# A mixture-of-experts layer moved from dense passes over all tokens to sorted pairs in 39 blocks

## The edit

The expert layer of layer 0 goes the way of layer 1. `place`, `sparse` and `combine` take a layer number, and layer 0 uses the same 39 blocks, rings and DRAM scratch. What layer 0 has of its own:

- ScalarE does all the copies of a block (turned columns, result rows) beside four silu operations of 128 columns, since VectorE is given the capacity search.
- The search of 8 rounds starts when the rows of the blocks are known. Its counting matmul follows every second block on TensorE.
- The gates, spread to 16 partitions for each expert as before, are turned (32 passes) and copied by ScalarE ahead of the first block.
- After block 30 the final gates are turned back to token-major by 16 matmuls of 8 columns; the two gates of each token are picked with the masks.
- The first bias is looked up for each block on VectorE; the second is added by four matmuls of 512 columns with the gates ahead of the last turning.

The diff, cut to its core (removed functions stand above in full; the changed semaphore counts of `place` and of the layer-1 blocks are left out):

```diff
...
+            def spread_gates():
+                pe.wait_ge(wide_ready, 1)
+                pe.wait_ge(tok_copied, NC)
+                for t in range(TILES):
+
+                    i = mm(psum[:, t // TPC, (t % TPC) * 128:(t % TPC + 1) * 128],
+                           ln_xc[:, t * 128:(t + 1) * 128], mat("ident"), start=True, stop=True)
+                i.then_inc(rep_ps, 1)
...
+            def sparse(layer):
+                past = layer * BLOCKS
...
+                def count_round(rnd):
+                    pe.wait_ge(thr_step, rnd * 5 + 4)
+                    mm(psum[:, 3, 0:1], mat("group"), thr_f["keep"][:], start=True, stop=True).then_inc(thr_counted, 1)
+
+                def gates_turned():
+                    pe.wait_ge(gates_final, 1)
+                    for t in range(TILES):
+                        j = mm(psum[:, 3, t * NE:(t + 1) * NE], gate_valid[:, t * 128:(t + 1) * 128], placing("first"),
+                               start=True, stop=True)
+                    j.then_inc(gates_back, 1)
+
+                pe.wait_ge(tok_copied, NC * layer + NC)
+                pe.wait_ge(rows_ready, layer + 1)
+                if layer == 0:
+                    pe.wait_ge(rep_ready, 1)
                 turn(0)
                 turn(1)
...
                     if i + 1 < BLOCKS:
                         up(i + 1)
                     down(i)
+                    if layer == 0 and i % 2 and i // 2 < ROUNDS:
+                        count_round(i // 2)
+                    if layer == 0 and i == GATES_TURNED:
+                        gates_turned()
+                if layer == 0:
+                    pe.wait_ge(gates_ready, 2)
+                    for c in range(NC):
+                        mm(psum[:, c, :], mat("b2_rows"), chunk(gate_valid, c), start=True, stop=False, skip_group_check=True)
                 for t in range(TILES):
-                    pe.wait_ge(y_summed, t + 1)
+                    pe.wait_ge(y_summed, TILES * layer + t + 1)
                     mm(psum[:, t // TPC, t % TPC * 128:(t % TPC + 1) * 128], y_sum[:, t, :], mat("ident"),
-                       start=True, stop=True).then_inc(turned_ps, 1)
+                       start=layer == 1, stop=True, skip_group_check=True).then_inc(turned_ps, 1)
...
-            experts()
+            place(0)
+            spread_gates()
+            sparse(0)
...
-            def experts():
...
+            def spread_gates():
+                act.wait_ge(rep_ps, 1)
+                f(gates_rep[:], banks(0, 4), ACT.Identity).then_inc(rep_ready, 1)
+
+            def hidden(n):
+                act.wait_ge(hidden_ps, n + 1)
+                if n >= 2:
+                    act.wait_ge(rows_ps, n - 1)
+
+            def silu_blocks():
+
+                def columns(i):
+                    act.wait_ge(turned_ps, i + 1)
+                    if i >= COL_RING:
+                        act.wait_ge(hidden_ps, i - COL_RING + 1)
+                    f(x_cols[:, i % COL_RING, :], psum[:, 4 + i % 2, 0:128], ACT.Identity).then_inc(cols_ready, 1)
+
+                def rows(i):
+                    k = i % OT_RING
+                    act.wait_ge(rows_ps, i + 1)
+                    if i >= OT_RING:
+                        act.wait_ge(put[k], 16 * (i // OT_RING))
+                    f(o_rows[:, k, :], psum[:, 6 + i % 2, 0:128], ACT.Identity).then_inc(o_rows_ready, 1)
+
+                columns(0)
+                columns(1)
+                act.wait_ge(bias_ready, 1)
                 for i in range(BLOCKS):
-                    act.wait_ge(hidden_ps, i + 1)
-                    if i >= 2:
-                        act.wait_ge(rows_ps, i - 1)
-                    f(hid[:, i % 2].rearrange("p h s -> p (h s)"), psum[:, i % 3, :], ACT.Gelu).then_inc(hidden_ready, 1)
-                act.wait_ge(place_ready, 5)
+                    hidden(i)
+                    for hc in range(HC):
+                        j = f(hid[:, i % 2, hc, :], psum[:, i % 3, hc * 128:(hc + 1) * 128], ACT.Silu, bias=block_b1[:, i, hc:hc + 1])
+                    j.then_inc(hidden_ready, 1)
+                    if i:
+                        rows(i - 1)
+                    if i + 2 < BLOCKS:
+                        columns(i + 2)
+                rows(BLOCKS - 1)
...
+            def weigh(layer):
+                act.wait_ge(gates_ready, 2 * layer + 2)
                 for t in range(TILES):
                     if t % TPC == 0:
-                        act.wait_ge(chunk_in[t // TPC], 48)
+                        act.wait_ge(chunk_in[t // TPC], 48 + 32 * layer)
                     f(y_sum[:, t, :], y_in[:, 0, t, :], ACT.Identity, scale=pair_gate[0][:, t:t + 1]).then_inc(y_first, 1)
...
-            def experts():
...
+            sparse(0)
...
+                if layer == 0:
+                    dve.wait_ge(router_loaded, 48)
+                    v.tensor_copy(tri_b[:], placing("earlier")).then_inc(place_ready, 1)
+                    v.memset(ones_b[:], 1.0).then_inc(place_ready, 1)
+                    dve.wait_ge(logits_ready, 1)
+                    step(v.tensor_tensor(rt["logit"][:], logits, each(router_b), ALU.add))
+                else:
+                    dve.wait_ge(logits_ready, 2)
+                    step(v.tensor_copy(rt["logit"][:], logits))
                 step(v.tensor_reduce(rs["max"][:], rt["logit"][:], AX.X, ALU.max))
                 v.tensor_tensor(rt["logit"][:], rt["logit"][:], wide(rs["max"]), ALU.subtract).then_inc(shifted_ready, 1)
-                dve.wait_ge(exp_ready, 1)
...
+                dve.wait_ge(exp_ready, layer + 1)
                 step(v.tensor_reduce(rs["sum"][:], rt["prob"][:], AX.X, ALU.add))
                 step(v.reciprocal(rs["inv"][:], rs["sum"][:]))
                 step(v.tensor_tensor(rt["prob"][:], rt["prob"][:], wide(rs["inv"]), ALU.mult))
                 v.tensor_tensor(either[:].rearrange("p e t -> p t e"), masks[:, 0], masks[:, 1], ALU.add).then_inc(place_ready, 1)
 
 
-                step(v.tensor_tensor(rs["sum"][:], rs["top1"][:], rs["top2"][:], ALU.add))
-                step(v.reciprocal(rs["inv"][:], rs["sum"][:]))
-                v.tensor_tensor(pair_gate[0][:], rs["top1"][:], rs["inv"][:], ALU.mult).then_inc(place_ready, 1)
-                v.tensor_tensor(pair_gate[1][:], rs["top2"][:], rs["inv"][:], ALU.mult).then_inc(place_ready, 1)
-
-                dve.wait_ge(count_ps, 2)
+                if layer:
+                    step(v.tensor_tensor(rs["sum"][:], rs["top1"][:], rs["top2"][:], ALU.add))
+                    step(v.reciprocal(rs["inv"][:], rs["sum"][:]))
+                    v.tensor_tensor(pair_gate[0][:], rs["top1"][:], rs["inv"][:], ALU.mult).then_inc(gates_ready, 1)
+                    v.tensor_tensor(pair_gate[1][:], rs["top2"][:], rs["inv"][:], ALU.mult).then_inc(gates_ready, 1)
+
+                dve.wait_ge(count_ps, 3 * layer + 2)
                 totals, ranks = (psum[:, b, 0:TILES * NE].rearrange("p (e t) -> p e t", e=NE) for b in (5, 6))
                 step(v.tensor_tensor_scan(running[:].rearrange("p e t -> p (e t)"), placing("no_reset"), psum[:, 5, 0:TILES * NE],
                                           0.0, ALU.mult, ALU.add))
                 step(v.tensor_scalar(block_i[:], slot_i[:], 7, None, ALU.logical_shift_right))
                 step(v.tensor_copy(lane_b[:], lane_i[:]))
                 step(v.tensor_copy(block_b[:], block_i[:]))
-                dve.wait_ge(pool_made, 6)
+                dve.wait_ge(pool_made, WIDES[layer])
                 v.tensor_tensor(lane_hot[:], lane_b[:].unsqueeze(1).to_broadcast([128, 128, PAIRS]), lane_wide[:],
                                 ALU.is_equal).then_inc(place_ready, 1)
                 step(v.tensor_tensor(block_hot[:], block_b[:].unsqueeze(1).to_broadcast([128, BLOCKS, PAIRS]), block_wide[:],
                 v.tensor_tensor(block_val[:, 1], block_hot[:], pair_no[:].unsqueeze(1).to_broadcast([128, BLOCKS, PAIRS]),
                                 ALU.mult).then_inc(place_ready, 1)
 
-                dve.wait_ge(count_ps, 3)
+                if layer == 0:
+                    step(v.tensor_tensor(rt["eq"][:], masks[:, 0], masks[:, 1], ALU.add))
+                    step(v.tensor_tensor(rt["gate"][:], rt["eq"][:], rt["prob"][:], ALU.mult))
+                    v.tensor_copy(gate_wide, rt["gate"][:].unsqueeze(3).to_broadcast([128, TILES, NE, REP])).then_inc(wide_ready, 1)
...
+            def block_biases():
+                step(v.tensor_tensor(block_of[:], tile_expert[:].unsqueeze(2).to_broadcast([128, BLOCKS, NE]),
+                                     placing("expert").unsqueeze(1).to_broadcast([128, BLOCKS, NE]), ALU.is_equal))
+                step(v.tensor_tensor(b1_of[:], block_of[:].unsqueeze(2).to_broadcast([128, BLOCKS, HC, NE]),
+                                     placing("b1").rearrange("p (h e) -> p h e", e=NE).unsqueeze(1).to_broadcast([128, BLOCKS, HC, NE]), ALU.mult))
```

(155 more changed lines are left out.)

286 lines of the change are left out of this document (70 added, 216 removed).

## What the kernel has to compute

```python
cap = int(math.ceil(CF * N / E))          # 308 places per expert, N = 2048, E = 8
probs = jax.nn.softmax(x @ Wr + br, axis=-1)
gates, ids = jax.lax.top_k(probs, 2)
order = jnp.lexsort((-flat_g, flat_ids))  # by expert, and by falling gate within one
...
valid = rank < cap                        # an expert keeps its 308 largest gates
...
h = jax.nn.silu(jnp.einsum('ecd,edh->ech', xg, W1) + b1[:, None, :])
out = jnp.einsum('ech,ehd->ecd', h, W2) + b2[:, None, :]
gated = out * disp_g.reshape(E, cap, 1)
y = jnp.zeros((N, Dm), x.dtype).at[disp_tok].add(gated.reshape(E * cap, Dm))
```

```python
top_w = top_w / jnp.sum(top_w, axis=-1, keepdims=True)
h = jax.nn.gelu(jnp.einsum('nc,ech->enh', xf, w1), approximate=False)
y = jnp.einsum('enh,ehc->enc', h, w2)
out = jnp.einsum('ne,enc->nc', comb, y)
```

## Where the time went without the edit

| what | value |
|---|---|
| median of 3 runs | 1396.14 us (1392.11 to 1396.33) |
| the profiled execution's own time | 1398.73 us |
| its span | 1396.9 us |
| TensorE matmul busy | 1263.5 us (90%) |
| VectorE busy | 957.5 us (69%) |
| ScalarE busy | 762.1 us (55%) |
| GpSimd busy | 260.5 us (19%) |
| mean granted TensorE clock | 0.925 of full speed |

### One profiled run, no edit

One profiled execution on the slowest core, in us unless ns is written; L12 is line 12 of the kernel. 1 busy time (PEld: TensorE's weight loads), 2 busy tenths in 40 slices (PEclk: granted clock), 3 DMA queues, 4 the chain that ended last, 5 costly groups with the idle time before them and its releaser, 6 DMA issues.

```text
span 1396.9 us, 19660 instructions
## 1 busy us (share of the span) xinstructions
PE 1263.5 (90%) x7288; PEld 547.5 (39%) x7288; DVE 957.5 (69%) x1541; ACT 762.1 (55%) x936; POOL 260.5 (19%) x253
## 2 busy tenths in 40 slices
PE   7667689999999879999999999999999999785886
PEld 5322255444443431333333333333233332284885
DVE  2599954731112579999999999999999992234223
ACT  2743334443333410678777777777777778431222
POOL 0088800021112430000000000000000000003773
PEclk9979978999999865899999999999999999856998
DMA  2065500032110141000000011101001100004886
GB/s 88 24 192 192 187 0 0 16 138 76 59 46 0 75 141 52 1 29 30 29 24 12 24 29 30 29 29 29 11 20 29 29 4 3 3 16 133 264 247 198
DMA packets 45322, 88.64 MB, mean 63 GB/s; under 512 B 10264, under 2 KB 18328, under 8 KB 43816
## 3 DMA queue, kind: packets, MB, share of 16 engines
q1 hardware_dynamic: 42384, 80.94, 18.3%
q0 software_dynamic: 2496, 5.12, 1.3%
q10 hardware_dynamic: 352, 1.38, 0.3%
HBM read 77.97 MB, written 9.14 MB: 62 GB/s over the span
## 4 chain that ended last, share of the span: by engine, by line
PE 73%; DVE 11%; issue 6%; DMA 4%; POOL 3%; ACT 3%; SPq 0%; DVEq 0%; POOLq 0%; ACTq 0%
PE psum L902 17%; PE psum L893 15%; PE psum L880 12%; PE psum L785 8%; PE psum L800 8%; DVE tile_max L1867 3%; DMA x_got<-xtok_dram,get_row 2%; PE psum L678 2%; PE psum L658 1%; DVE ssm_h L1552 1%; PE psum L669 1%; PE psum L876 1%; ACT probs L1214 1%; POOL y_dram L1409 1%; PE psum L992 1%
## 5 line engine op out<-in xcount | busy, mean ns | idle before, releaser
L1867 DVE TENSOR_REDUCE tile_max<-psum 128x1 f32<-128x512 f32 x1024 | 636.8, 683 | 15.9 <-PE psum L876 9.1
L1214 ACT ACTIVATE probs<-psum 128x1024 f32<-128x1024 f32 x512 | 496.4, 1021 | 137.5 <-PE psum L893 136.4
L880 PE MATMUL psum<-k_stack,q_stack 64*128 64x512 bf16 x1014 | 357.4, 398 | 1.9 <-DVE tile_max L1867 1.7
L893 PE MATMUL psum<-q_stack,k_stack 64*128 64x512 bf16 x1024 | 285.1, 381 | 1.3 <-ACT probs L1214 0.7
L902 PE MATMUL psum<-probs,v_head 128*32 128x512 f32 x2048 | 272.8, 605 | 0.6 <-ACT probs L1214 0.6
L880 PEld LDWEIGHTS psum<-k_stack,q_stack 64*128 64x128 bf16 x1014 | 92.3, 94 | 304.3 <-DVE tile_max L1867 256.8
L1144 ACT ACTIVATE hidden<-psum,b1s 128x512 f32<-128x512 f32 x128 | 87.3, 688 | 116.5 <-PE psum L785 115.8
L893 PE MATMUL psum<-q_stack,k_ext 64*128 64x512 bf16 x512 | 145.7, 380 | 0.0
L893 PE MATMUL psum<-q_stack,ln_xc 64*128 64x512 bf16 x512 | 136.8, 376 | 0.0
L1380 POOL TENSOR_TENSOR max_parts<-row_max,no_shift 128x8 bf16<-128x8 f32 x32 | 6.4, 201 | 636.0 <-DVE row_max L1860 636.0
L785 PE MATMUL psum<-normT,w1s 128*128 128x512 f32 x256 | 117.9, 603 | 2.5 <-ACT hidden L1144 1.4
(11 more groups left out here) (271 smaller groups left out, 1274.8 us busy)
## 6 DMA issues: line engine op xcount, KB each, us to landing
ssm_b<-bc_dram SPq DMA_DIRECT2D x32, 512.0 KB, 4.3
w1r<-w SPq DMA_DIRECT2D x39, 256.0 KB
w2r<-w SPq DMA_DIRECT2D x39, 256.0 KB
gate_bc<-gates_dram SPq DMA_DIRECT2D x8, 1024.0 KB, 5.3
k_stack<-k_dram SPq DMA_DIRECT2D x60, 96.0 KB
q_stack<-q_dram SPq DMA_DIRECT2D x32, 96.0 KB
bc_p<-bc_dram SPq DMA_DIRECT2D x5, 512.0 KB, 5.6
w1s<-w SPq DMA_DIRECT2D x8, 256.0 KB, 2.7
```

Of the source, the lines that this page charges most:

```text
L880: mm(bank, q_stack[side_rows(side), u, 0, at:at + 128], k_stack[side_rows(side), u, c * C:(c + 1) * C], start=True, stop=True).then_inc(s1 ...
L893: return mm(psum[:, 2 * slot + side, :], k[side_rows(side), kt * 128:(kt + 1) * 128], q_stack[side_rows(side), u, part, at:at + C], start= ...
L1214: f(probs[:, kt % 4, hf * HALF:(hf + 1) * HALF], banks(2 * slot, 2), ACT.Exp, scale=SCALE).then_inc(p_ready, 1)
L1867: v.tensor_reduce(tile_max[:, qt, c:c + 1], psum[:, bank, :], AX.X, ALU.max).then_inc(s1_read, 1)
```

## Forecast, written ahead of the run

TensorE was taken to bound the first expert layer with dense matmuls of every expert over all tokens. The terms 93.7 - 2.5 - 4 - 3 gave 84 us saved, so 1312 us, range 1303 to 1329.

## On the chip

Run time went down by 5.6%.

The changed kernel takes 1319.11 us (median of 4 runs, 1312.88 to 1323.08) against 1396.24 us before (4 runs, 1392.11 to 1402.11). The ratio is 0.9441, 95% interval 0.939 to 0.9491: 77 us faster. The profiled execution has a span of 1316.4 us.

The account below looks back on a forecast made before the run.

Parts of the forecast that it names:

- The exchange at the second layer's price: First expert layer, logits to last add: 243.8 us becomes the second layer's 150.2 us, saving 93.7 us, all on the path.
- Gates spread ahead of the first block, charged 2.5 us: Before layer 0's first block: 3.73 us turning plus 1.88 us copy, partly hidden behind the first gather; 2.5 us charged.
- Gates turned back after block 30, charged 4 us: Layer 0 after block 30: turning the gates back stalls TensorE, and GpSimd with it, for about 4 us.
- The capacity search costs nothing by itself: VectorE in layer 0: some 60 us of search ends well before block 30 of a near 100 us block stage; no charge.
- 3 us for VectorE's long passes beside GpSimd's DMA issue and a lower clock in the next layer norm together: Layer 0's blocks and the following layer norm: long VectorE operations beside DMA issue, plus lower clock behind sparser matmuls; 3 us.
- ScalarE's chain: ScalarE in layer 0's blocks: six small operations, an estimated 1.7 us a block, fit within GpSimd's 2.5 us a block.
- The feared way to a slower kernel: Layer 0: search or ScalarE holds blocks at 4.9 us, not 2.5; 94 us more, end near 1405 us; slower 0.03.

## Afterwards

### Why the prediction was right, and which term was too small

The prediction said 1312 us in a range of 1303 to 1329; the kernel took 1319.11 us, 77 us less than before (ratio 0.9441, interval 0.939 to 0.9491). The main cause of the gain is the one it named. The dense expert stage was bound by TensorE, 237.2 us of matmuls in 243.9 us, because every expert worked on all 2048 tokens. In sorted blocks TensorE needs 127.8 us, and the stage lasts 164.0 us. That is 79.9 us off a stretch that the next layer norm waits for, and the median fell by 77.

**The exchange at the second layer's price.** The prediction took the stage of the other expert layer, 150.2 us from logits to last add, as the price of the new form, which would save 93.7 us. This held: a layer that already does the work is a better model than a count of columns. The block stage, from the first turned block to the read-back of the rows, has a pace that neither TensorE's work nor the bytes give. It was read as GpSimd's, which issues a gather and a scatter per block, 32 issues in 40 us in the second layer. Two runs bear this out. With the scatter replaced by plain stores from another queue, which leaves the rows out of their places, the 39 blocks took 100.0 instead of 113.5 us; with most weight loads cut to a quarter, which leaves wrong weights in place, they still took 111.6 us.

**Gates spread ahead of the first block, charged 2.5 us.** Measured 2.4 us: 36.8 us from logits to first block against 34.4 in the second layer. The turning ran at less than full clock (5.83 us instead of 3.73, with a granted clock of 0.50 in its first part, from 243 to 246 us). It began in the shadow of the sorting's last steps; what released the first block at 250.71 us was the copy of 1.88 us behind it, where in the second layer it is the first gather. So the 2.4 us are the part that nothing hid.

**Gates turned back after block 30, charged 4 us.** The group is 3.64 us long in the trace, and behind it GpSimd waits 3.41 us for the rows of a block where 0.30 is usual, in part because of a granted clock of 0.50 in the next block's matmuls. With its matmuls set apart, one behind each of 16 blocks, the block stage fell by 1.6 us, which is within what the second layer's untouched stage varies by (101.6 to 103.3 us over the eight traces), and by 3.1 us where most of VectorE's late passes were left out too. The charge was right in kind and nearly in size, about 3 us against 4.

**"The capacity search costs nothing by itself".** This held for its eight rounds and failed for its end. The search is over at 309.4 us, well before the gates are needed at 339.07, and the counting passes of its rounds left GpSimd's issues beside them at 0.94 to 1.00 us. The passes that follow the rounds do not leave them alone, and GpSimd sets the pace. While VectorE runs a pass with two SBUF inputs, or a comparison at double rate (1.29 us for 2048 elements instead of 2.35), GpSimd's indirect DMA issue stands still: 4.11 us instead of 0.99 beside the scan, about 2.1 us beside the 2.35 us passes. In all, five issues took 12.2 us where 4.9 is usual. With these passes cut to one, which leaves out the ranking of equal gates at the threshold, the block stage fell by 5.4 us and the kernel took 1306.8 us (ratio to before 0.9367, interval 0.9327 to 0.9406). With two more scans, whose results are not used, behind two more counting passes the block stage grew by 6.2 us, while the issues beside the counting passes stayed at 0.97 to 0.99 us. The Trainium skill, "SBUF — State Buffer", section "SBUF: two separate sides", says that a VectorE operation in a two-port mode, or with two SBUF inputs against a GpSimd operation that reads SBUF, takes a port pair that the two engines share and blocks GpSimd for the whole instruction; a VectorE operation with at most one SBUF input and outside the two-port modes does not contend with GpSimd. The traces agree on which passes hold an issue and which don't: the counting pass, one SBUF input with an accumulated output, held none. That the shared ports are the reason was not tested apart. The same section puts the starving of DMAs issued from GpSimd down to the two-port modes; here passes with two SBUF inputs did it as well (4.11 us beside the scan), and the measurement decides.

**3 us for VectorE's long passes beside GpSimd's DMA issue and a lower clock in the next layer norm together.** The prediction named this contention, and its charge is the term that was mis-sized. The held issues were lengthened by 7.3 us, of which 5.4 went when all passes but one were left out, and nothing of the charge was needed for the clock. The read-back and combination, which had no charge of their own, took 13.7 instead of 12.7 us. From the last add to the first attention maximum the changed kernel took 45.9 us at a granted clock of 0.93, against 50.6 us at 0.81 before. The six runs with edits inside the expert layer ranged from 45.9 us at 0.93 to 50.9 us at 0.81, so this is no gain of the change either. In all, the stretch from the logits to the last add was forecast at 159.7 us and took 164.0. The other 3 us between 1312 and 1319 are within what executions of one kernel differ by (10 us here).

**ScalarE's chain.** The feared way to a slower kernel, ScalarE or the search holding each block at 4.9 us, did not come. ScalarE was busy 62 of the 113.5 us, 1.6 us a block against an estimated 1.7, and in 20 us of the blocks with ScalarE's work but none of VectorE's (310 to 330 us) GpSimd made 17 issues, the pace of the second layer.

### What to carry to other kernels

Where another stage of the same kernel already has the new form, take its measured length from landmark to landmark as the base and price only what differs. An engine's free time is not free if its work takes something from the pacing engine: before putting long VectorE passes beside GpSimd's DMA issues, see which of them have two SBUF inputs or run at double rate, and keep those out of that stretch. Once blocks are paced by GpSimd's issues, fewer issues help and fewer bytes hardly do: cutting most weight loads to a quarter gave 1.9 us, half of the issues 13.5 us.

### What the runs showed of the hardware

A held issue of an indirect DMA ends about 0.8 us after the VectorE pass that held it, whatever the pass: the comparison ends at 297.89 and the issue at 298.73, the scan at 302.34 and its issue at 303.14, the masked pass at 304.73 and its issue at 305.57. The hold is one-sided in these traces. The next VectorE pass starts on time while the issue is still finishing, and the passes keep their lengths (4.42, 2.35, 2.29 us). So each such pass costs GpSimd at most one issue's wait, and short passes with gaps between them might let issues through; this was not tried. One more hold stands off the critical path: beside the 1.46 us pass with two SBUF inputs that looks up the first bias, the first gather's issue took 2.05 us, against 1.04 us for the first gather of the second layer.
